# One of 128 row gathers of a batch moved from an indirect DMA of GpSimd to 128 one-row transfers of SyncE

## What was changed

The last gather (k = 15) of head 3 of each batch is not done by GpSimd. At the end of turn b, after its store, SyncE writes the column of 128 chosen indices to a DRAM list, reads it back as one row of one partition, loads the numbers into registers in four groups of 32, and issues 128 transfers of one row of 1 KB each, with the address from a register, into a tile `single`. TensorE waits for all of them ahead of that product and takes `single` for the ring's tile. The counts of the waits on the gathers go from 16 to 15 for that head.

```diff
+            def single_rows(batch):
+                sp.wait_ge(single_chosen, batch + 1)
+                sp.dma_start(row_list, index_next[:, ROW_COL:ROW_COL + 1]).then_inc(index_out, 16)
+                sp.wait_ge(index_out, 16 * (batch + 1))
+                sp.dma_start(row_index[:, :], row_list.rearrange("p o -> o p")).then_inc(index_back, 16)
+                sp.wait_ge(index_back, 16 * (batch + 1))
+                wait(sp, S["diag_used"], 2 * (HEADS * (batch - 1) + ROW_HEAD) + 2)
+                sp.nop(nofuse=True)
+                for j in range(P // ROW_GROUP):
+                    places = [sp.alloc_register(f"place{next(serial)}") for _ in range(ROW_GROUP)]
+                    sp.load(places, row_index[0:1, j * ROW_GROUP:(j + 1) * ROW_GROUP])
+                    for r in range(ROW_GROUP):
+                        p = j * ROW_GROUP + r
+                        place = sp.snap(places[r], donate=True, min_val=0, max_val=HEADS * KEYS * KEYS - 1)
+                        sp.dma_start(single[p:p + 1, :], io["memory"][bass.ds(place, 1), :])\
+                            .then_inc(single_in[j], 16)
...
             def body(b, front, choice, back):
...
+                if choice:
+                    single_rows(b - 1)
             run(sp, body)
...
-                        for k in range(TOP):
+                        for k in range(TOP - (h == ROW_HEAD)):
...
                     row = ring[:, (h % 2) * TOP + k, :]
+                    if h == ROW_HEAD and k == TOP - 1:
+                        for arrived in single_in:
+                            wait(pe, arrived, 16 * ROW_GROUP * (batch + 1))
+                        row = single
...
-                        pe.wait_ge(rows_in[h % 4], 16 * TOP * (2 * batch + h // 4 + 1))
+                        pe.wait_ge(rows_in[h % 4], gathered(h % 4, batch, h // 4))
...
+                    if j == ROW_COL // (2 * TOP):
+                        wait(dve, index_out, 16 * batch)
                     own.do(dve.tensor_tensor(two(index_next[:, cols]), found[:, 1, :, :], two(head_base[:, cols]),
                                              ALU.add))
```

More of the change, by code:

```diff
@@ L1 @@
+import itertools
 import concourse.bass as bass
@@ L38 @@
 HOPS = 4 * (HEADS + 1)
+ROW_HEAD, ROW_GROUP = 3, 32
 GATED_FIRST, EARLY_STATES = 1, 20
@@ L180, in build @@
         running = nc.dram_tensor("running", (EDGES, NCH), F32).ap()
+        row_list = nc.dram_tensor("row_list", (P, 1), I32).ap()
         carried_nodes = nc.dram_tensor("carried_nodes", (NODES, NCH), F32).ap()
@@ L1223, in later_layers @@
         routed = sb("routed", [P, 4, HID + 1], F32, c)
+        single, row_index = sb("single", [P, 2 * D], F32, c), sb("row_index", [1, P], I32, c)
         x, z, zn, zT, xo, x_cur, zH, zH_next, adjT = tiles("x z zn zT xo x_cur zH zH_next adjT", [P, D])
@@ L1273, in later_layers, with gathered @@
         rows_in = [sem(f"rows_in{j}", c) for j in range(4)]
+        single_in = [sem(f"single_in{j}", c) for j in range(P // ROW_GROUP)]
+        single_chosen, index_out, index_back = (sem(n, c) for n in ("single_chosen", "index_out", "index_back"))
+        row_list, ROW_COL = m["row_list"], ROW_HEAD * TOP + TOP - 1
+        def gathered(j, batch, half):
+            each, first = (2 * TOP - 1, TOP - 1) if j == ROW_HEAD else (2 * TOP, TOP)
+            return 16 * (each * batch + first + TOP * half)
         block = c.enter_context(nc.Block())
@@ L1316, in _ @@
                 .then_inc(S["carried_in"], 16)
+            serial = itertools.count()
+            def single_rows(batch):
[14 more added lines that the diff above has]
+                            .then_inc(single_in[j], 16)
+                    for place in places:
+                        sp.free_register(place)
             experts = io["route_wr"].rearrange("(l e k p) c -> e p l k c", l=2, e=17, k=2)
@@ L1506, in front, with gathered_products @@
                     yield from layer(b)
-            def gathered_products(n, h, k0):
+            def gathered_products(batch, n, h, k0):
                 for k in range(k0, k0 + 4):
@@ L1547, in back @@
                     if q == 0:
-                        pe.wait_ge(rows_in[h % 4], 16 * TOP * (2 * batch + h // 4 + 1))
+                        pe.wait_ge(rows_in[h % 4], gathered(h % 4, batch, h // 4))
                         wait(pe, S["kv_ready"], n)
-                    gathered_products(n, h, 4 * q)
+                    gathered_products(batch, n, h, 4 * q)
                     if q == 3:
@@ L2028, in copy_index @@
                 for j in range(4):
-                    wait(dve, rows_in[j], 16 * TOP * (2 * batch - 1 + half))
+                    wait(dve, rows_in[j], gathered(j, batch - 1, half))
                 cols = slice(half * 4 * TOP, (half + 1) * 4 * TOP)
@@ L2082, in choose @@
                     link(dve.tensor_reduce(soft_sum[:, :], soft[:, :, :], AX.X, ALU.add))
+                    if j == ROW_COL // (2 * TOP):
+                        dve.sem_inc(single_chosen, 1)
                     link(dve.reciprocal(soft_sum[:, :], soft_sum[:, :]))
```

## The computation

```python
# x: (64, 128, 128); HEADS = 8, 16 entries chosen of 128 * 128 per head
kv_scores, indices = _pk(x, Wq_pk, pk_keys)          # (b, n, 8, 16): softmax weights, chosen entries
ind = indices + offsets[None, None, :, None]         # each head has 16384 entries of its own
k = jnp.einsum('bnhk,bnhkd->bnhd', kv_scores, keys_table[ind])
v = jnp.einsum('bnhk,bnhkd->bnhd', kv_scores, values_table[ind])
sim = jnp.where(causal, jnp.einsum('bihd,bjhd->bhij', q, k), neg)
out = jnp.einsum('bhij,bjhd->bhid', softmax(sim), v)
return out.transpose(0, 2, 1, 3).reshape(b, n, HEADS * DIM) @ Wo
```

## Where the time went without the edit

| what | value |
|---|---|
| time, median of 3 | 14007.59 us |
| profiled execution: time, span | 14010.72 us, 14009.0 us |
| busy: PE, DVE, ACT, POOL | 9308.6, 8862.9, 5634.4, 10145.1 us |
| POOL, gathers of the memory (L1356) | 8192 instructions, 7894.9 us busy |
| POOL, idle just before these gathers, and most of it | 2668.4 us, of it 2403.2 us "issue" |
| PE at L1515, idle until a gather had landed | 162.0 us |
| 8172 to 8336 us, one turn: busy PE, DVE, POOL | 131.34, 108.41, 124.40 us of 164.00 |
| granted TensorE clock in that turn | 0.86 |
| adjT, from issue to landing, median | 1.8 us |

### Profiler output for the unedited kernel

How to read it: one execution, slowest core, us unless ns; L and a number is a source line. 1 busy time by engine, 2 the same in 40 slices (tenths; PEclk the granted TensorE clock), 3 DMA queues, 4 the chain that set the end, 5 groups by cost and what they waited for, 6 DMA issues and landing times.

```text
span 14009.0 us, 237592 instructions
## 1 busy us (share of the span) xinstructions
PE 9308.6 (66%) x66479; PEld 8121.3 (58%) x66479; DVE 8862.9 (63%) x34439; ACT 5634.4 (40%) x15166; POOL 10145.1 (72%) x10520
## 2 busy tenths in 40 slices
PE   2566520002777877777877777787777787777776
PEld 1455520001566766666766667676666676666665
DVE  9666643334766666666666666666666666666663
ACT  0233300001444544444544444454444454444442
POOL 0677777775577777777777777777777777777777
PEclk9777755555788888888888888888888888888887
DMA  5000012221233333333333333333333333333333
GB/s 212 10 7 6 6 37 22 22 22 20 81 108 108 108 110 108 108 108 108 108 108 110 108 108 108 108 109 111 108 108 108 108 108 109 110 108 109 108 108 100
DMA packets 584657, 1255.95 MB, mean 90 GB/s; under 512 B 207145, under 2 KB 309050, under 8 KB 574652
## 3 DMA queue, kind: packets, MB, share of 16 engines
q0 software_dynamic: 466976, 1089.02, 28.7%
q1 hardware_dynamic: 107132, 140.66, 2.9%
q10 hardware_dynamic: 9504, 12.98, 0.3%
HBM read 1153.16 MB, written 88.80 MB: 89 GB/s over the span
## 4 chain that ended last, share of the span: by engine, by line
DVE 33%; PE 18%; issue 12%; POOL 8%; ACT 3%; DVEq 1%; DMA 1%; POOLq 0%; ACTq 0%; PEldq 0%
POOL ring L1356 8%; PE kT_ps L1515 4%; PE v_ps L1516 4%; DVE diag L2094 4%; DVE pair_sum L2065 2%; DVE pair_sum L2069 2%; DVE found L2071 2%; DVE vals_i L2022 2%; DVE rest L2021 2%; DVE vals_i L2024 2%; PE wide L1496 1%; DVE vals L2020 1%; PE wide L1380 1%; DVE pair_sum L2050 1%; DVE vals L2023 1%
## 5 line engine op out<-in xcount | busy, mean ns | idle before, releaser
L1356 POOL DMA_INDIRECT ring<-in_memory,index x8192 | 7894.9, 964 | 2668.4 <-issue 2403.2
L1515 PE MATMUL kT_ps<-diag,ring 128*128 128x128 f32 x16384 | 3553.4, 303 | 162.1 <-DMA ring<-in_memory,index 162.0
L1516 PE MATMUL v_ps<-ring,diag 128*128 128x128 f32 x16384 | 3542.1, 301 | 41.7 <-issue 41.2
L1515 PEld LDWEIGHTS kT_ps<-diag,ring 128*128 128x128 f32 x16384 | 2879.4, 220 | 236.4 <-issue 119.5
L1516 PEld LDWEIGHTS v_ps<-ring,diag 128*128 128x128 f32 x16384 | 2851.7, 218 | 0.0
L842 POOL DMA_INDIRECT sorted_src<-moved,place x1120 | 1114.5, 995 | 706.3 <-DVE place L754 378.1
L931 POOL DMA_INDIRECT rows<-node_table,index x1056 | 999.0, 946 | 341.8 <-issue 335.4
L1717 ACT ACTIVATE diag<-ident,mem_w 128x128 f32<-128x128 f32 x4096 | 1244.7, 386 | 0.2 <-issue 0.2
L2094 DVE TENSOR_SCALAR diag<-ident,mem_w 128x128 f32<-128x128 f32 x4096 | 870.0, 301 | 227.7 <-PE v_ps L1516 191.6
L1011 PE MATMUL ends_ps<-ident,ends 128*32 128x128 f32 x3 | 0.8, 413 | 1402.8 <-DVEq L1167 1402.8
L1780 DVE SCALAR_TENSOR_TENSOR x<-wide,w_exp,x 128x128 f32<-128x128 f32 x512 | 179.2, 350 | 1152.6 <-PE wide L1372 1152.2
(11 more groups left out here) (470 smaller groups left out, 21459.5 us busy)
## 6 DMA issues: line engine op xcount, KB each, us to landing
ring<-in_memory,index POOLq DMA_INDIRECT x8192
running<-zero_row SPq DMA_DIRECT2D x48, 1024.0 KB, 26.3
routed<-in_route_wr SPq DMA_DIRECT2D x128, 257.0 KB
sorted_src<-moved,place POOLq DMA_INDIRECT x1120, 2.1
rows<-node_table,index POOLq DMA_INDIRECT x1056, 2.9
segment_first<-zero_row SPq DMA_DIRECT2D x16, 1024.0 KB, 17.9
running<-state ACTq DMA_DIRECT2D x66, 192.0 KB, 2.1
adjT<-in_adjT SPq DMA_DIRECT2D x128, 64.0 KB, 1.8
```

The costliest lines, as they stand in the source:

```text
L1356: pool.indirect_dma_start(out=ring[:, (h % 2) * TOP + k, :], out_offset=None, in_=io["memory"], in_offset=bass.IndirectOffsetOnAxis(ap=ind ...
L1515: pe.matmul(kT_ps[:, 0:D], row[:, 0:D], d, start=(k == 0), stop=(k == TOP - 1))
L1516: last = pe.matmul(v_ps[:, 0:D], d, row[:, D:2 * D], start=(k == 0), stop=(k == TOP - 1))
```

## Timing with the edit

Run time went up by 20.6%.

The kernel takes 16889.59 us, the median of 4 runs (16870.97 to 16898.67), against 14007.26 us before on the same chip: 1.2056 times the time before (95% interval 1.2041 to 1.207), 2882 us more. The forecast was slower, at 15,930 us with a range to 16,850; the time lies 40 us above that range. The profiled execution has a span of 16888.1 us and a mean granted TensorE clock of 0.762 (before 0.823).

The account below looks back on a forecast made before the run. It took GpSimd's gathers (160 us) and the hop chain as both near the 163.6 us turn. `adjT` 35 us late less 4 given back, 62 x 31 = 1920 us more, gave 15,930 us, range 15,200 to 16,850.

Parts of the forecast that it names:

- the load would come too late and stall all engines: Next turn's `adjT`, behind 128 row issues in SyncE's program, lands too late for TensorE; little overlaps; slower 0.94.
- the size of the stall: At the projections: `adjT` some 35 us too late, in the 62 turns that have rows ahead of a front.
- the term for the list: After the store, list out and back: two dependent transfers of about 2 us with a wait each, 5 us.
- what is given back: 4 us a turn off the stall, for waits on gathers that vanish and a clock above 0.86.
- store itself: First term on SyncE at the turn's end: the store, 0.4 us.
- up to the issue of `adjT`: On SyncE after the rows: `routed` and `adjT`, 3 us.
- landing: Last term: `adjT` lands 1.8 us later, about 69 us after the store.
- The row term: 128 one-row issues on SyncE at an estimated 0.46 us each with register work for the address, 59 us.
- The deadline: When TensorE needs `adjT`: at the projections, 34.4 us after the store.
- the gather taken off GpSimd would be worth less than 80 us: One gather off GpSimd, 1.25 us a turn or 80 us in all; gains less, as the hop chain keeps most length.
- The other side: Issues of 0.2 us or less bring `adjT` in time and hide the rows: about 13,940 us; faster by over 0.2% 0.04.

## Review

### Why the prediction was right in kind and too low

**The main cause is the place of 128 slow issues in SyncE's program, ahead of the next turn's load of `adjT`.** With the rows at the end of the turn, `adjT` is issued 80.8 us after the store instead of 3.2 us, and TensorE waits 2987.8 us for it, 49.0 us in each of 61 turns; the kernel became 2882 us slower. With the same 8192 one-row transfers in the middle of the turn, ahead of the wait for its end, the kernel took 14024.26 us, 0.9999 of the time before. With the loads ahead of the rows, but both at the turn's start, it took 14230.43 us, 209 us more than the kernel before beside it. With 64 rows instead of 128 the wait fell by 35.0 us a turn and the time by 34.8.

**That the load would come too late and stall all engines was right.** The prediction said that the rows stand ahead of the next turn's `adjT`, that TensorE would wait for it and that the other engines would stop with it. VectorE and ScalarE stand with TensorE (0.22 and 0 us busy in 30 us of the stall), and GpSimd fills the ring of two heads and stops (3133.9 us of waits for TensorE).

**The step that failed is the size of the stall, and in it the term for the list: 5 us were put down, and it took 14.6.** The forecast was 35 us of lateness a turn, 31 after what is given back, where 52 and 48 came in the turn shown; the time was put at 15,930 us and is 16889.59. The forecast had `adjT` landed 69 us after the store; in the turn from 8186.40 us TensorE resumes after 83.5 us. Term by term in that turn:

| step after the store | predicted | measured |
|---|---|---|
| store itself | 0.4 | 0.4 |
| list to DRAM, back, up to the first row | 5 | 14.6 (8.5 + 3.7 + a register load of 2.0, and gaps) |
| 128 rows | 59 | 59.9 |
| up to the issue of `adjT` | 3 | 5.9 |
| landing | 1.8 | 2.7 |

The list is 9.6 us of the 14.3 us by which the landing comes later than forecast; the way to the issue of `adjT` is 2.9, the landing 0.9 and the rows 0.9. Two dependent transfers were taken at about 2 us each, the landing of large ones; the transfer of 128 numbers from 128 partitions to DRAM took 8.8 us from issue to landing in the median of its 64 times, though it moves half a KB. The direction does not explain it: with the rows in mid-turn the store of 64 KB from 128 partitions to DRAM landed in 1.9 us in the median. Nor do the gathers beside it: the first list of the run was written when no gather ran and the DMA engines were busy 0.03 of the time, and its read back was issued 8.1 us later, 6.4 us in the kernel with the rows in mid-turn. The row term came out right by luck of two parts: a row costs 0.42 us from issue to issue, not 0.46, and three register loads of 2.1 us stand between the groups. The Trainium skill, on the page "DMA: Bandwidth & Descriptors" in the section Specifications, says that transfers under 512 B make the DMA engine read, modify and write. The 4-byte pieces here agree in direction (8.8 us beside 1.8 us for the 64 KB of `adjT` before), but no run changed the size of the pieces alone. The first list of the run, in SyncE's timeline and the window between its two transfers (the columns as above):

```profile
3535.55 0.34 SPq L1333 DMA_DIRECT2D row_list<-index_next  x1
3543.68 0.29 SPq L1335 DMA_DIRECT2D row_index<-row_list  x1
```

```profile
3535.90:3543.70 7.80, 1.28 (x4) 0.68 (x3) 6.87 (x38) 1.56 (x2) 0.00 (x0) 0.50 0.03 1
```

**The deadline was read from the wrong row.** The prediction took the moment at which TensorE needs `adjT` from the projections of the attention, 34.4 us after the store. The wait for `adjT` stands one step earlier, ahead of the transposition of z in the same hop, which ran at 8202.24 us, 31.3 us after the store (the turn's store starts at 8170.91):

```profile
8202.24 0.47 PE L1367 MATMUL small<-ident,z 128*128 128x128 f32 x1
```

That is another 3 us, and with it the lateness is 17 us over the forecast. The lateness in this turn is 83.5 - 31.3 = 52.2 us; the turn grew by 211.4 - 163.6 = 47.8 us.

**What was given back, 4 us a turn, was the right size, and the reasons given hold for a part of it at most.** The prediction gave back 4 us a turn for waits on gathers that vanish and for a clock above 0.86. In the turn shown 52.2 - 47.8 = 4.4 us came back, all of it behind the stall: from the matmul that waits for `adjT` to the store the turn takes 127.93 us, against 132.30 before. The windows of that part, after the change and before it:

```profile
8269.88:8397.81 127.93, 106.46 (x684) 92.97 (x685) 81.83 (x325) 64.84 (x181) 92.16 (x96) 0.88 0.34 98
8202.24:8334.54 132.30, 107.89 (x686) 92.82 (x686) 85.51 (x349) 64.80 (x181) 100.28 (x106) 0.87 0.36 105
```

The granted clock there is 0.88 against 0.87, and TensorE is busy 1.4 us less, so the clock gives little; over the whole turn it is 0.79, as it falls to 1.2 GHz (0.50) while TensorE stands. In that turn no wait of TensorE for a gather vanished, since the trace before has none in it; over the whole run these waits fell from 162.0 to 98.1 us, 1 us a turn. VectorE has 24 instructions and 3.7 us less to do there, as it did them earlier. That this is what shortened the turn was not tested.

**That the gather taken off GpSimd would be worth less than 80 us was right.** With one gather less and nothing in its place the kernel took 13963.98 us, 58 us less than before. The change can't show it, since GpSimd's length is not what ends its turns.

**The other side did not come.** The prediction said that with 0.2 us or less a row `adjT` would arrive in time and the kernel would take about 13,940 us. A row costs 0.42 us. Nor would 0.2 us have been enough: by the terms above, an estimate, 128 rows at 0.2 us with their three register loads take 32 us and `adjT` lands 56 us after the store, some 24 us late. With the rows in mid-turn they were hidden at full price (14024.26 us), and even then the gather's 58 us did not show.

The range of the forecast, 15,200 to 16,850 us, was said to span 0.38 to 0.56 us a row; taken back to 62 turns of 128 rows it spans 0.37 to 0.58. It allowed for the price of a row only, and that term came out right.

### What to carry to other kernels

An engine that only issues transfers has a program order, too: before work is put on it, find what stands behind that work and when it is wanted, and count each transfer by the time from issue to issue, not by its bytes. Here 60 us of issuing cost 46 us a turn in one place, 3.4 us in a second, and in a third only the 0.9 us a turn that one gather less had gained. A chain of tiny dependent steps (list out, list back, registers) is priced from rows of tiny transfers, or bounded widely where the trace has none.

### What the runs showed of the hardware

- **128 transfers of one row of 1 KB took 59.9 us of SyncE.** An issue of a one-row transfer is 0.224 to 0.294 us long, and rows follow each other at 0.42 us with the address work; one transfer of 64 KB (`adjT`) took 0.35 us to issue. The Trainium skill, "DMA: Bandwidth & Descriptors", section "Issuing engines are not separate DMA queues", calls the time to initiate a DMA "usually small relative to the DMA itself". For a single row this case agrees: with the loads ahead of the rows, the last row landed 1.7 us after its issue. The 59.9 us are the sum of 128 issues one after another, and what stands behind them in SyncE's program waits for that sum.
- **A load of 32 numbers from SBUF into SyncE's registers takes 2.1 us** (2035 to 2201 ns, 256 times).
- **The way back to the start of SyncE's loop grew with its length.** From the last row to `routed` it is 3.8 us with 128 rows and 1.5 us with 64. With 128 rows ahead of the store instead, it is 4.2 us from the store to `routed`, against 1.6 us before. Instruction queue 14 on the page of the profile fits: 468 packets before, 474 with 64 rows, 840 with 128, which is 366 more, 6 for each of 61 turns. The Trainium skill, "Runtime: NRT & Kernel Launch", section "Instruction fetch mechanics", says that a taken branch to a target outside the window held forces a fetch by DMA before execution goes on; the counts agree with that, though no run separates it from other steps on that way. With 128 rows and with 64:

```profile
q14 instruction: 840, 6.88, 0.2%
```

```profile
q14 instruction: 474, 3.88, 0.1%
```

- **VectorE's first copy of a turn came later where the list was written right after the store.** It waited 388.6 / 60 = 6.5 us after the change and 377.2 / 60 = 6.3 us with half of the rows, but 3.4 us before (205.2 / 60), 3.5 us with the rows in mid-turn (207.3 / 60) and 3.3 us with the loads first (204.6 / 62). The profile shows nothing that it waited for ("issue"). Only the two kernels that write the list at that instant show it. In the 8.5 us of the list's transfer the DMA engines are busy 0.91 of the time and VectorE 0.21 us; in the same 8.5 us behind the store of the kernel before, 0.66 of the time and 4.1 us. Whether the one causes the other was not tested. These are 3 us a turn that came before hop 7, under the stall for `adjT`, and so cost nothing here.
